# A decoder layer in groups of sequences: second buffers for four loads, a new order of all engines, new PSUM banks

## The diff under test

Token rows (`x_tok`), contexts (`ctx_T`), masks and group probabilities get a second buffer each, so their loads wait for the user of two groups ago and not of the last one. SP issues its transfers in a new order, with the x_T and context loads first. The largest lag goes from 4 to 5, and PE, ACT, DVE and POOL get new orders of the same pieces of work with other lags; the banks of PSUM are dealt out anew. The computation of each piece is unchanged. Cut: the rest of the bank table, the readers' new buffer indices, the end of the order of PE, and the orders of ACT and DVE.

```diff
-LAST_LAG = 4
+LAST_LAG = 5
...
-    7: [("gate_up", 2, 4), ("invT", 0, 3), ("proj2", 0, 3), ("x2T", 0, 3), ("gate_up", 0, 3)],
+    0: [("pv1", 0, 3), ("sumsq", 0, 3), ("probT", 4, 4), ("probT", 7, 4), ("gate_up", 2, 5), ("logits", 0, 3),
+        ("logits", 4, 3), ("energies", 0, 2), ("probT", 2, 3)],
...
-        x_tok = sb("x_tok", [P, GB, D])
+        x_tok = sb("x_tok", [P, 2, GB, D])
-        ctx_T = sb("ctx_T", [P, KT])
-        gprob = sb("gprob", [P, GB, SK])
-        mask_i = sb("mask_i", [P, GB, SK], I32)
+        ctx_T = sb("ctx_T", [P, 2, KT])
+        gprob = sb("gprob", [P, 2, GB, SK])
+        mask_i = sb("mask_i", [P, 2, GB, SK], I32)
...
             def load_x(i):
-                sp.wait_ge(x_bo_ready, at(i, 1, 0))
-                sp.dma_start(x_tok[:, :, :], x[i * GB:i * GB + GB].rearrange("b p d -> p b d")).then_inc(x_in, 16)
+                sp.wait_ge(x_in, at(i, 16, 0))
+                sp.wait_ge(x_bo_ready, at(i, 1, -1))
+                sp.dma_start(x_tok[:, i % 2, :, :], x[i * GB:i * GB + GB].rearrange("b p d -> p b d")).then_inc(x_in, 16)
 
             def load_context(i):
-                sp.wait_ge(v2_done, at(i, 1, 0))
-                sp.wait_ge(k2_done, at(i, 1, 0))
-                sp.dma_start(ctx_T[:, :], ctxT[:, i * GB:i * GB + GB, :].rearrange("p b k -> p (b k)"))\
+                sp.wait_ge(ctx_in, at(i, 16, 0))
+                sp.wait_ge(v2_done, at(i, 1, -1))
+                sp.wait_ge(k2_done, at(i, 1, -1))
+                sp.dma_start(ctx_T[:, i % 2, :], ctxT[:, i * GB:i * GB + GB, :].rearrange("p b k -> p (b k)"))\
                   .then_inc(ctx_in, 16)
 
             def load_mask(i):
-                sp.wait_ge(neg_ready, at(i, 1, 0))
-                sp.dma_start(mask_i[:, :, :], mask[i * GB:i * GB + GB].rearrange("b p k -> p b k")).then_inc(mask_in, 16)
+                sp.wait_ge(mask_in, at(i, 16, 0))
+                sp.wait_ge(neg_ready, at(i, 1, -1))
+                sp.dma_start(mask_i[:, i % 2, :, :], mask[i * GB:i * GB + GB].rearrange("b p k -> p b k"))\
+                  .then_inc(mask_in, 16)
 
             def load_gprob(i):
-                sp.wait_ge(prob_ready, at(i, GB, 0))
-                sp.dma_start(gprob[:, :, :], gp[i * GB:i * GB + GB].rearrange("b p k -> p b k")).then_inc(gp_in, 16)
+                sp.wait_ge(gp_in, at(i, 16, 0))
+                sp.wait_ge(prob_ready, at(i, GB, -GB))
+                sp.dma_start(gprob[:, i % 2, :, :], gp[i * GB:i * GB + GB].rearrange("b p k -> p b k")).then_inc(gp_in, 16)
 
             def store_group(i):
                 sp.wait_ge(out_ready, at(i, GB, GB))
@@ -326,17 +330,17 @@
             def turn(t):
                 if follows(t, 0):
                     load_x_T(t)
-                if runs(t, 2):
-                    load_rows(t - 2)
+                    load_context(t)
+                if runs(t, 3):
+                    store_combine(t - 3)
+                    load_rows(t - 3)
+                if follows(t, 1):
+                    load_mask(t - 1)
+                    load_gprob(t - 1)
+                if runs(t, 5):
+                    store_group(t - 5)
                 if follows(t, 0):
                     load_x(t)
-                    load_context(t)
-                    load_mask(t)
-                    load_gprob(t)
-                if runs(t, 1):
-                    store_combine(t - 1)
-                if runs(t, 4):
-                    store_group(t - 4)
 
...
             def turn(t):
+                if runs(t, 4):
+                    prob_transpose(t - 4, 0, 3)
+                if runs(t, 3):
+                    values_first(t - 3)
+                if runs(t, 5):
+                    combine_transpose(t - 5)
+                    gate_up(t - 5, 1)
+                if runs(t, 2):
+                    project_qk(t - 2)
+                if runs(t, 3):
+                    sum_squares(t - 3)
+                if runs(t, 4):
+                    values_second(t - 4, 0, 2)
+                    values_second(t - 4, 0, 3)
+                if runs(t, 3):
+                    output_first(t - 3)
+                if runs(t, 4):
+                    prob_transpose(t - 4, 1, 0)
+                    prob_transpose(t - 4, 1, 1)
+                    prob_transpose(t - 4, 1, 2)
+                    prob_transpose(t - 4, 1, 3)
+                    values_second(t - 4, 1, 0)
+                    values_second(t - 4, 1, 1)
+                    inverse_transpose(t - 4)
+                    values_second(t - 4, 1, 2)
+                    values_second(t - 4, 1, 3)
+                if runs(t, 5):
+                    gate_up(t - 5, 2)
+                if runs(t, 4):
+                    output_second(t - 4)
+                if runs(t, 5):
+                    gate_up(t - 5, 3)
+                    gate_up(t - 5, 4)
+                if runs(t, 3):
+                    x1_transpose(t - 3)
+                if runs(t, 5):
+                    gate_up(t - 5, 5)
+                if runs(t, 3):
+                    queries_second(t - 3)
+                if runs(t, 5):
+                    expert_down(t - 5, 0)
+                    gate_up(t - 5, 6)
+                if runs(t, 3):
+                    logits(t - 3, 0)
+                if runs(t, 5):
+                    expert_down(t - 5, 1)
+                    expert_down(t - 5, 2)
+                    gate_up(t - 5, 7)
+                    expert_down(t - 5, 3)
+                if runs(t, 4):
+                    x2_transpose(t - 4)
+                if runs(t, 3):
+                    logits(t - 3, 1)
+                if runs(t, 5):
+                    expert_down(t - 5, 4)
+                    gate_up(t - 5, 8)
+                if runs(t, 4):
+                    router(t - 4)
+                if runs(t, 5):
+                    expert_down(t - 5, 5)
                 if runs(t, 2):
                     project_uv(t - 2)
+                if runs(t, 3):
+                    context_values(t - 3)
+                if runs(t, 2):
+                    context_keys(t - 2)
+                if runs(t, 5):
+                    expert_down(t - 5, 6)
+                    expert_down(t - 5, 7)
+                if runs(t, 2):
+                    energies(t - 2)
+                if runs(t, 4):
+                    gate_up(t - 4, 0)
                 if runs(t, 3):
                     prob_transpose(t - 3, 0, 0)
                     prob_transpose(t - 3, 0, 1)
...
             def turn(t):
-                if runs(t, 2):
-                    add_bo(t - 2)
+                if runs(t, 3):
+                    shift(t - 3, 0)
+                if runs(t, 5):
+                    weight_hidden(t - 5, 6)
+                    weight_hidden(t - 5, 7)
+                if runs(t, 3):
+                    group_prob(t - 3, 0)
+                    shift(t - 3, 1)
+                    group_prob(t - 3, 1)
+                if runs(t, 2):
                     root_first(t - 2)
-                if runs(t, 4):
+                if runs(t, 5):
+                    root_norm3(t - 5)
+                if runs(t, 2):
+                    root_norm1(t - 2)
+                    mask_term(t - 2)
+                if runs(t, 4):
+                    weight_hidden(t - 4, 0)
                     weight_hidden(t - 4, 1)
-                if runs(t, 2):
-                    root_norm1(t - 2)
+                    weight_hidden(t - 4, 2)
                 if runs(t, 3):
                     root_norm2(t - 3)
                 if runs(t, 4):
-                    weight_hidden(t - 4, 2)
                     weight_hidden(t - 4, 3)
                     weight_hidden(t - 4, 4)
+                if runs(t, 1):
+                    add_bo(t - 1)
+                if runs(t, 4):
                     weight_hidden(t - 4, 5)
-                    weight_hidden(t - 4, 6)
-                if runs(t, 2):
-                    shift(t - 2, 0)
-                if runs(t, 4):
-                    weight_hidden(t - 4, 7)
-                if runs(t, 2):
-                    group_prob(t - 2, 0)
-                    shift(t - 2, 1)
-                    group_prob(t - 2, 1)
-                if runs(t, 4):
-                    root_norm3(t - 4)
-                if runs(t, 1):
-                    mask_term(t - 1)
-                if runs(t, 3):
-                    weight_hidden(t - 3, 0)
...
```

More of the change, by code:

```diff
@@ L36 @@
 NBIAS = 6
-LAST_LAG = 4
+LAST_LAG = 5
 TENANTS = {
[L43 to L53, removed]
-    7: [("gate_up", 2, 4), ("invT", 0, 3), ("proj2", 0, 3), ("x2T", 0, 3), ("gate_up", 0, 3)],
+    0: [("pv1", 0, 3), ("sumsq", 0, 3), ("probT", 4, 4), ("probT", 7, 4), ("gate_up", 2, 5), ("logits", 0, 3),
+        ("logits", 4, 3), ("energies", 0, 2), ("probT", 2, 3)],
+    1: [("proj1", 0, 3), ("gate_up", 3, 5), ("logits", 1, 3), ("logits", 5, 3), ("gate_up", 8, 5),
+        ("energies", 1, 2)],
+    2: [("combT", 0, 5), ("qk", 0, 2), ("q2", 0, 3), ("logits", 2, 3), ("logits", 6, 3), ("energies", 2, 2)],
```

(334 more changed lines are left out.)

5 lines of the change are left out of this document (removed).

## The computation

```python
# x 32x128x128, ctx_1024 32x77x128, group_prob and mask 32x128x77
# attention: 8 heads, no softmax
q, u, k, v = x@Wq.T+bq, silu(x@Wu.T+bu), x@Wk.T+bk, silu(x@Wv.T+bv)
out = (einsum(elu(q), elu(k)) * tril) @ v              # heads of 16
x = layernorm(x + (u * rms_norm(out, scale)) @ Wo.T + bo)
# cross attention: 16 heads
logits = q2 @ k2.T / sqrt(8) + (1 - mask) * -1e9
x = layernorm(x + ((softmax(logits) * group_prob) @ v2) @ wo + bo2)
# experts
s, i = top_k(x @ router_w.T + router_bias, 2); combine[i] = softmax(s)
hidden = silu(x @ gate_k) * (x @ up_k)                 # 16 experts of 64
x = layernorm(x + sum_k combine_k * (hidden_k @ down_k) + shared(x))
```

## Where the time went without the edit

| | before |
|---|---|
| median of 3 runs | 580.3 us (578.04 to 581.37) |
| profiled execution, time / span | 583.34 us / 581.5 us |
| mean granted clock of PE | 0.983 |
| busy PE, PEld | 477.4 us (82%), 390.1 us (67%) |
| busy DVE | 446.3 us (77%) |
| busy POOL | 349.0 us (60%) |
| busy ACT | 293.0 us (50%) |
| chain of waits by share | POOL 23%, issue 23%, DVE 17%, PE 11%, ACT 5%, DMA 4% |

### Its profile

One profiled execution on the slowest core, in us unless ns is written; L12 is line 12 of the kernel. 1 busy time (PEld: TensorE's weight loads), 2 busy tenths in 40 slices (PEclk: granted clock), 3 DMA queues, 4 the chain that ended last, 5 costly groups with the idle time before them and its releaser, 6 DMA issues.

```text
span 581.5 us, 14508 instructions
## 1 busy us (share of the span) xinstructions
PE 477.4 (82%) x4768; PEld 390.1 (67%) x4768; DVE 446.3 (77%) x1269; ACT 293.0 (50%) x674; POOL 349.0 (60%) x418
## 2 busy tenths in 40 slices
PE   3438589998887898998889889898889889897874
PEld 2316367776766777776768677786768667775764
DVE  5556476979787787879688787878788786878664
ACT  1116355454646465564637455464737465554531
POOL 3037275676657576576658576666657576666634
PEclk9999689999999999999899999999999999999998
DMA  7100040401305040402204040411305050401230
GB/s 180 41 0 19 0 104 7 92 20 45 65 5 116 2 113 7 110 10 60 60 1 118 2 113 7 98 23 47 73 1 119 1 113 8 99 22 42 44 90 21
DMA packets 47149, 30.50 MB, mean 52 GB/s; under 512 B 15570, under 2 KB 47076, under 8 KB 47076
## 3 DMA queue, kind: packets, MB, share of 16 engines
q1 hardware_dynamic: 45768, 29.18, 22.1%
q10 hardware_dynamic: 1308, 0.40, 0.3%
HBM read 27.21 MB, written 2.36 MB: 51 GB/s over the span
## 4 chain that ended last, share of the span: by engine, by line
POOL 23%; issue 23%; DVE 17%; PE 11%; ACT 5%; DMA 4%; SPq 2%; DVEq 1%; POOLq 0%; ACTq 0%
POOL prob L1383 7%; DMA x_T<-in_xT 4%; POOL hidden_w L1391 4%; POOL rstd L1351 3%; DVE hidden L1133 3%; PE rows L426 2%; DVE stats L982 2%; POOL mean_shift L1355 2%; POOL neg L1371 2%; PE upper L570 2%; POOL rms L1342 2%; POOL x_bo L1337 2%; DVE y L976 1%; DVE silu_g L1123 1%; PE upper L621 1%
## 5 line engine op out<-in xcount | busy, mean ns | idle before, releaser
L1391 POOL TENSOR_TENSOR hidden_w<-hidden,weight_rows 128x256 f32<-128x256 f32 x128 | 92.5, 730 | 53.0 <-PE upper L621 47.1
L1383 POOL TENSOR_TENSOR prob<-logit,gprob 128x1232 f32<-128x1232 f32 x32 | 82.9, 2589 | 40.1 <-issue 40.1
L1376 POOL TENSOR_TENSOR logit<-logit,neg_max 128x1232 f32<-128x1232 f32 x32 | 72.1, 2252 | 39.0 <-DVE neg_max L1021 20.3
L621 PE MATMUL upper<-w_down_half,hidden_w 128*128 128x128 f32 x512 | 76.3, 282 | 1.8 <-POOL hidden_w L1391 1.8
L621 PEld LDWEIGHTS upper<-w_down_half,hidden_w 128*128 128x128 f32 x512 | 65.0, 191 | 8.9 <-POOL hidden_w L1391 7.2
L1351 POOL TENSOR_TENSOR rstd<-var_eps,minus_half_power 128x2 f32<-128x2 f32 x48 | 34.2, 713 | 50.0 <-DVE var_eps L992 50.0
L788 ACT ACTIVATE prob_T<-rows 77x512 f32<-77x512 f32 x112 | 60.8, 587 | 5.8 <-PE rows L542 5.6
L542 PE MATMUL rows<-ident,prob 128*77 128x128 f32 x448 | 58.7, 277 | 3.3 <-POOL prob L1383 3.3
L542 PEld LDWEIGHTS rows<-ident,prob 128*77 128x77 f32 x448 | 50.7, 149 | 7.9 <-POOL prob L1383 4.3
L1013 DVE TENSOR_TENSOR logit<-rows,neg 128x616 f32<-128x616 f32 x64 | 49.0, 790 | 6.6 <-PE rows L533 6.1
L783 ACT ACTIVATE logit<-logit 128x1232 f32<-128x1232 f32 x32 | 39.4, 1232 | 22.6 <-POOL logit L1376 22.6
(11 more groups left out here) (147 smaller groups left out, 1086.7 us busy)
## 6 DMA issues: line engine op xcount, KB each, us to landing
weight_rows<-v_scratch SPq DMA_DIRECT2D x32, 512.0 KB, 6.3
x_T<-in_xT SPq DMA_DIRECT2D x16, 128.0 KB, 2.2
x_tok<-in_x SPq DMA_DIRECT2D x16, 128.0 KB, 6.5
out_x<-y_out SPq DMA_DIRECT2D x16, 128.0 KB, 1.9
ctx_T<-in_ctxT SPq DMA_DIRECT2D x16, 77.0 KB, 6.1
mask_i<-in_mask SPq DMA_DIRECT2D x16, 77.0 KB, 5.8
gprob<-in_gp SPq DMA_DIRECT2D x16, 77.0 KB, 2.1
w_gate<-in_gate SPq DMA_DIRECT2D x1, 512.0 KB, 5.3
```

Of the source, the lines that this page charges most:

```text
L621: mm = pe.matmul(ps("down")[:, D * b:D * b + D], h[:, j % 2, P * b:P * b + P], w_down_half[:, j, :], start=(j == 0 and b == 0), stop=(j == ...
L1376: pool.tensor_tensor(logit[:, b, :, :], logit[:, b, :, :], spread(neg_max[:, b, :], P, H2, SK), ALU.add)\
L1383: pool.tensor_tensor(prob[:, b, :, :], logit[:, b, :, :], gprob[:, b, :].unsqueeze(1).broadcast_to([P, H2, SK]), ALU.mult)\
L1391: pool.tensor_tensor(hidden_w[:, j % 2, :], hidden[:, j % 2, :], weight_rows[:, j, :], ALU.mult)\
```

## Expected

The prediction took a loop of waits through the x_T load as the bound, above a floor of PE work. First q projection 9.3 + 15 periods x 31.0 + 90 for tail and filling = 564 us, stated as 563, range 546 to 590.

## On the chip

Run time went up by 3.6%.

| | before | after |
|---|---|---|
| median | 580.84 us (4 runs) | 601.56 us (4 runs, 598.88 to 604.81) |
| ratio after / before | | 1.036, 95% interval 1.0288 to 1.0433 |
| span of the profiled execution | 581.5 us | 598.7 us |
| mean granted clock of PE | 0.983 | 0.924 |
| busy PE / DVE / ACT / POOL | 477.4 / 446.3 / 293.0 / 349.0 us | 491.1 / 464.9 / 297.1 / 347.8 us |

A forecast was written before the change was run, and what follows sets the result against it.

The forecast's parts named there:

- A period of 31.0 us: Predicted time per group in the changed kernel, down from 32.96 us, counted 15 times in the forecast.
- the 2 us that it took off the period: Predicted gain per group from x_T leaving the loop and second buffers for tokens, contexts, masks and group probabilities.
- a gap of 3.5 us: Per group, the part of 32.96 us above 29.5 us of PE work, ascribed to a loop through all engines.
- The period of 32.96 us as a loop through x_T's load: Waits from combine store through next x_T load into q projection, once a period; the change takes 3.2 us off the path.
- The floor is PE's work, 29.5 us a group: Ninety per cent of a group's 32.96 us is PE work, the least possible while every matmul stays unchanged.
- The deeper pipeline costs 12 us: A group spans some 0.8 turn more; thin filling and draining turns make that 0.4 period, on top of the 77.9 us tail.
- Slower, 592 us: Rows landing 6.3 us after the combine store, POOL's weighting and mask behind, keep the period at 33 us; slower: chance 0.24.

## Afterwards

### Why the kernel became slower, and where the prediction went wrong

**The main cause.** The new order of the DMA queue puts the store of the output rows behind the expert weights' rows, the mask and the group probabilities, and the tile that it reads, `y_out`, has a single buffer. The store then lands 6.0 us after its issue and not 1.9 us, and ACT, which may not overwrite `y_out` earlier, idles 60.9 us (2.3 us before). ACT takes its work in the order of its list, so the first norm behind the held one is late, and PE waits 44.3 us for it (9.8 us before). With it the x1 transposes, the logits and, along the chain of waits, the next combine store (the store of the router's weights, once per group) are late, and the loop is closed. With a second buffer for `y_out` and nothing else altered, the changed kernel takes 561.05 us where it took 601.56 us; with one buffer and the store issued ahead of the combine store it takes 563.37 us. Either is 3.6 to 3.7% faster than the kernel before (ratios 0.9643 and 0.9631). So the rest of the change gains, and one misplaced store took back more than that.

The Trainium skill says, on its page "DMA: Bandwidth & Descriptors", section "Queues, rings and completion order", that each DMA engine consumes the descriptors of a ring in order. The traces fit this: the same 128 KB take 6.0 us to land behind the rows and 2.1 us ahead of them. They do not tell the order in a ring from a rate that is merely shared with the rows.

**A period of 31.0 us: this is the step that failed; the changed kernel's was 33.73 us.** The forecast multiplied 15 periods, from one group to the next, by 31.0 us. Of the new queue it asked only which loads are early enough, and gave the store at its end no cost, though the diff moves it from ahead of the rows to behind them. That store cost 2.9 us a period (33.73 less 30.82): with only a second buffer for `y_out` added the period is 30.82 us, and PE is busy 93 to 95% of the steady part. That this lies so near 31.0 us does not bear out the forecast's reason, as the next step shows: the 2 us that it took off the period were a share of a gap of 3.5 us, not worked out, and the agreement is in part luck.

**The period of 32.96 us as a loop through x_T's load, of which 3.2 us leave: wrong as a reason.** The load was on the chain of waits, but it was not the only path of that length. The trace before shows it already, in the waits of the q projection (L426) for x_T in the whole launch (us in total, times):

```profile
  PEld rows L426: 5.7, 12
...
  PE rows L426: 2.8, 7
```

PE's matmuls waited 2.8 us for x_T in 16 groups, its weight loads 5.7 us: the 3.2 us a period were for the most part not idle time of PE. With that load alone issued early in the kernel before, the time was 584.59 us against 584.85 us (ratio 1.0011, 0.9962 to 1.0059). The q projection stands in PE's order behind the transpose of the combine weights, and the PE work between them takes 3.77 us against 3.99 us by way of the load. A chain names one path; the prediction took the length of a piece of it for a saving, without asking how long the engine at its end stood idle and what else ends at the same point.

What shortens the period in the changed kernel once the store is out of the way is the change as a whole, orders, buffers and banks; they were not timed one by one. One candidate has no figure of its own in the forecast: in the kernel before PE waited longer for the contexts, which also got a second buffer, than for x_T.

```profile
PE upper L510 <- DMA ctx_T<-in_ctxT: 14.2, 14, 1.8
```

With x_T issued early in the kernel before this wait was 17.7 us, and in the changed kernel it is gone. That it is what the period gains is not shown.

**The floor is PE's work, 29.5 us a group: not contradicted.** No kernel here got its mean period under it; the shortest is 30.39 us. PE did at full clock what it did before (477.1 us busy with the second buffer, 477.4 us in the kernel before). The figure itself came from two stretches shorter than a period and is a little high: over ten periods of the kernel before, 222 to 549 us, PE is busy 286.58 us, 28.7 us a group.

**The deeper pipeline costs 12 us: nearly right.** Up to the first combine store the changed kernel needs 7.7 us more, and behind the last one 2.3 us more, 10.0 us together.

**Slower, 592 us, if the rows or the mask close a new loop through the queue: the right place, the wrong transfer.** The loop does run from the combine store through the queue, but the output store is its last link. The mask was the next: POOL waited 31.9 us for it in the changed kernel, and with the mask and group probabilities issued early beside the store the kernel takes 548.62 us. The stated range ended at 590 us, below this slower case although the forecast gave being slower a chance of 0.24.

**The clock** adds to the loss; that it is not the origin is read from the runs without the wait. While ACT waits, PE works 0.25 us of 3.00, and the next 3.5 us run at a granted clock of 0.54. With the wait taken away by a buffer the stretches from 280 to 400 us are at 1.00, and PE's busy time for the same matmuls falls from 491.1 to 477.1 us. How much of the 40 us between the two kernels is the clock and how much the hold itself was not measured apart. Not all of the lower mean clock (0.924 against 0.983) is due to the wait: from 20 to 40 us, in the filling, ahead of the first output store, it is 0.50 where it was 1.00 before.

### What to carry to other kernels

When a queue is reordered, follow every transfer in it to whoever waits for its completion, stores too: a store makes a wait for the engine that next writes its source, and in a single buffer that wait is as hard as a load's. Issued ahead of the rows, or with a second buffer, nobody waited for this store; place small transfers with a deadline ahead of the large one that all wait behind. And before a link of the chain is counted as a gain, read how long the engine at its end really stood idle, and look for what else ends at the same point: taking a 3.2 us piece out of the chain was worth nothing where PE's own order was 0.2 us shorter.

### What was not expected of the hardware

The hold of PE of some 3 us cost more than itself: after 0.25 us of work in 3.00, the granted clock was 0.54 over the next 3.5 us, in which PE was busy 3.36 us, in the middle of a kernel whose PE is busy 82% of the span. The Trainium skill's page "TensorE: Matmul & The Clock Gate", section "What's actually happening", gives 1.2 GHz as the clock of the array's idle state. The trace agrees: 0.54 of the full 2.4 GHz is near that level.
